# First attention: first scores ahead of the value products, twelve filler products ahead of everything

**Trace summary.** How to read it: one execution, slowest core, us unless ns; L and a number is a source line. 1 busy time by engine, 2 the same in 40 slices (tenths; PEclk the granted TensorE clock), 3 DMA queues, 4 the chain that set the end, 5 groups by cost and what they waited for, 6 DMA issues and landing times.

```text
span 182.2 us, 2552 instructions; the slowest of 8 cores (175.6 to 182.2 us)
## 1 busy us (share of the span) xinstructions
PE 162.8 (89%) x915; PEld 99.8 (55%) x915; DVE 108.1 (59%) x272; ACT 80.1 (44%) x158; POOL 43.1 (24%) x54
## 2 busy tenths in 40 slices
PE   6599999998988899996999768879799999899994
PEld 1286553465734343433345226458647996378993
DVE  0647877045499599983766995136660038676531
ACT  2652548526531523124325111764017585557550
POOL 2016100030075575474572600006000003000000
PEclk9755999999999999999999999999759999999999
DMA  4250000000111201111110200000000000000001
GB/s 104 67 209 0 0 4 0 0 2 0 61 31 29 58 29 48 46 40 32 43 43 18 56 2 0 0 0 4 0 0 0 4 2 0 0 0 4 0 0 58
DMA packets 2332, 4.51 MB, mean 25 GB/s; under 512 B 656, under 2 KB 1296, under 8 KB 2320
## 3 DMA queue, kind: packets, MB, share of 16 engines
q0 software_dynamic: 1024, 2.10, 4.2%
q1 hardware_dynamic: 1008, 1.73, 3.2%
q10 hardware_dynamic: 288, 0.52, 0.9%
HBM read 3.82 MB, written 0.52 MB: 24 GB/s over the span
## 4 chain that ended last, share of the span: by engine, by line
PE 65%; DVE 20%; ACT 5%; DMA 4%; issue 3%; DVEq 2%; ACTq 0%
PE pd L735 12%; PE pd L975 4%; DMA x<-x_dram 4%; PE pq L588 3%; DVE expT L1621 3%; PE pc L602 2%; DVE hot_late L1621 2%; PE pd L602 2%; PE pa L757 2%; PE pq L962 2%; PE pq L882 2%; PE pa L882 2%; PE pq L541 2%; PE pa L521 2%; ACT cells L1246 2%
## 5 line engine op out<-in xcount | busy, mean ns | idle before, releaser
L502 POOL DMA_INDIRECT got<-cell_table,rows_all x32 | 31.5, 984 | 32.6 <-DMA got<-cell_table,rows_all 14.4
L735 PE MATMUL pd<-hot_late,table 128*128 128x512 f16 (+1 forms) x112 | 22.3, 349 | 0.0
L1186 ACT ACTIVATE corner_rows<-pc 128x512 f32<-128x512 f32 x10 | 6.0, 597 | 28.6 <-PE pc L747 25.3
L735 PEld LDWEIGHTS pd<-hot_late,table 128*128 128x128 f16 x112 | 10.6, 98 | 10.1 <-issue 1.6
L1621 DVE TENSOR_SCALAR hot_late<-asked,wts 128x512 f16<-128x512 f16 x48 | 14.2, 365 | 0.3 <-issue 0.3
L1655 DVE TENSOR_TENSOR hot_weighed<-pd,corner_rows 128x512 f32<-128x512 f32 (+1 forms) x11 | 7.0, 640 | 9.7 <-PE pd L735 7.6
L735 PE MATMUL pd<-expT,table 128*128 128x512 f16 x48 | 11.2, 380 | 1.1 <-DVE expT L1621 0.7
L1227 ACT ACTIVATE expT<-pq 128x512 f32<-128x512 f32 x16 | 8.8, 599 | 5.3 <-PE pq L588 5.1
L1621 DVE TENSOR_SCALAR expT<-asked,wts 128x512 f16<-128x512 f16 x32 | 9.4, 364 | 0.0
L735 PEld LDWEIGHTS pd<-expT,table 128*128 128x128 f16 x48 | 4.5, 99 | 6.2 <-DVE expT L1621 0.9
L975 PE MATMUL pd<-got 128*128 128x128 f32 x64 | 7.8, 275 | 0.0
(11 more groups left out here) (333 smaller groups left out, 350.0 us busy)
## 6 DMA issues: line engine op xcount, KB each, us to landing
wts<-weights_dram SPq DMA_DIRECT2D x1, 1006.0 KB, 5.1
x<-x_dram ACTq DMA_DIRECT2D x2, 256.0 KB, 6.0
got<-cell_table,rows_all POOLq DMA_INDIRECT x32
cell_table<-tabS SPq DMA_DIRECT2D x1, 256.0 KB, 2.6
out_dram<-got SPq DMA_DIRECT2D x1, 128.0 KB, 1.7
out_dram<-got SPq DMA_DIRECT2D x2, 64.0 KB, 1.6
wts<-weights_dram SPq DMA_DIRECT2D x1, 96.5 KB, 5.5
wts<-weights_dram SPq DMA_DIRECT2D x1, 71.5 KB, 5.2
```

Of the source, the lines that this page charges most:

```text
L502: nc.gpsimd.indirect_dma_start(got[:, t, k, :], None, table, bass.IndirectOffsetOnAxis(ap=rows_all[:, at:at + 1], axis=0)).then_inc(got_in ...
L735: last = nc.tensor.matmul(to, table16[:, k, part, :], hots(i)[:, k, own], start=k == 0 and part == 0, stop=k == TCHUNKS - 1 and part == PA ...
L1186: return nc.scalar.activation(to, bank, ACT.Copy)
```

**Starting point.**

| | us |
|---|---|
| measured, median of 3 | 184.14 (183.96 to 184.38) |
| profiled execution | 184.0 |
| its span, slowest core (core 0) | 182.2 |
| spans of cores 0 to 7 | 182.2, 175.6, 179.3, 176.9, 178.8, 181.7, 179.8, 177.9 |

**Reference program.**

```python
q = einsum('rc,bcn->bnr', Wq, xf);  k = einsum('rc,bcn->brn', Wk, xf)
v = einsum('rc,bcn->bnr', Wv, xf)
attn = softmax(einsum('bnr,brm->bnm', q, k) / sqrt(32), axis=-1)
out = einsum('cr,brn->bcn', Wp, einsum('bnm,bmr->brn', attn, v)) + x
```

**Patch.** Twelve fillers run ahead of the first product instead of seven. The first scores are issued ahead of the values, and the values stand where two fillers stood, between the first and the second scores. The waits inside each function are unchanged.

```diff
-            warm_up(d1, 7)
+            warm_up(d1, 12)
             l0_qk(0)
             l0_qk(1)
+            l0_scores(0)
             l0_v()
-            l0_scores(0)
-            warm_up(b0, 2)
             l0_scores(1)
             l1_weights()
             warm_up(b0, 1)
```

**Outcome.** The edit cost 1.4% of the run time.

The changed kernel takes 184.89 us, median of 15 runs (183.64 to 187.22); the kernel before took 183.96 us in 15 runs beside it (180.77 to 184.69). The ratio is 1.014, 95% interval 1.010 to 1.018: slower. All ratios, and the spans given over several executions, leave out runs of a kernel that lie well above its fastest; many of the kernel before do, so the medians of all runs are only 0.93 us (0.5%) apart. The profiled execution took 183.97 us.

A forecast was written before the change was run, and what follows sets the result against it. TensorE was taken to bound this stretch, at the low clock on the slowest core. -3.3 + 0.9 = -2.4 us gave 181.7 us; expecting half of the gain gave 183.0 us, range 180.6 to 185.5 us.

The forecast's parts named there:

- a gain of 3.3 us on the slowest core: Head of the kernel: high clock from the first product on, worth up to 5.15 - 1.8 = 3.3 us there.
- a cost of 0.9 us: Values between first and second scores: at 1.87 us they push core 1's third scores from 11.77 to about 12.7 us.
- half of the net gain: Idle stretch before the first scores: one core cooling there sets the time, so half of 2.4 us is expected, giving 183.0 us.
- More fillers give the cores the high clock from the first product on: Idle stretch from 4.1 to 6.3 us: five more fillers, about 0.43 us each, should give more cores the high clock.
- lead of 5.03 us at the third scores: Before the change: core 1 starts the third scores at 11.77 us, the slowest core at 16.80 us.
- The strongest way to the slower side: A core at low clock through scores, values and second scores: these start at about 15.9 us, kernel 185.4 us; slower 0.35.

**Why the prediction was wrong.**

The prediction was 183.0 us, faster, from a gain of 3.3 us on the slowest core, a cost of 0.9 us, and the view that cores that lose their clock in the new idle stretch would cost half of the net gain. Measured was 184.89 us, slower by a ratio of 1.014 (1.010 to 1.018).

The main cause: with the first scores ahead of the values, TensorE idles 2.1 to 2.4 us for ScalarE and VectorE, then does 0.6 us of scores and then the value products, sixteen thin records (32 columns each). All eight cores drop from 2.4 to 1.2 GHz between 10.5 and 13 us and stay there until 15.5 to 18.5 us; the stretch from the first scores to the bound product, a small product of the next layer that waits for the first attention's maxima, grows from 19.83 to 22.67 us in the mean of the cores. With nine filler products in the idle stretch and nothing else changed it is 20.65 us, and the kernel takes 1.000 (0.996 to 1.004) of the time before. The clock costs 2.0 us of the 2.8; the rest, 0.8 us, is the place of the values. The mean core span over 18, 13 and 10 executions tells the same: 178.9 us before, 181.5 us after the change, 179.8 us with the idle stretch filled, with a mean granted clock of 0.981, 0.969 and 0.981.

Point by point:

- *More fillers give the cores the high clock from the first product on.* Right. The four query/key products of core 4, under way from 5.75 us, took 2.12 us after the change, and on no core did they run at the low clock; on core 5 of the kernel before they took 4.16 us. As the values no longer stood ahead of them either, the first scores started at 9.89 us instead of 11.17 in the mean.
- *That is worth 3.3 us on the slowest core.* Too much, and it was taken as lasting to the end. With twelve fillers alone the bound product came 0.9 us earlier in the mean and 1.6 us on the latest core (32.16 against 33.79 us), two cores still lost the clock near 11 us, and two with a fast head lost 3 us to later falls of the clock. That kernel took 0.990 of the time before (0.984 to 0.996), under 2 us. The prediction's lead of 5.03 us at the third scores also compares two chains; by the timelines these scores start at 16.24 and 11.77 us, 4.47 us apart.
- *The values on the path cost 0.9 us.* Right while the clock stays up: with the idle stretch filled, a core that kept the clock took 0.92 us more from the first scores to the bound product than with the values ahead of the scores, and with nine fillers in the values' place it was 0.83 us. Over nine executions with those fillers the typical core lost more, for a part that no trace shows.
- *Some cores lose the clock and keep little; half the gain stays.* This is the step that failed. It treated the loss as an accident of a few cores, although core 4 of the kernel before had lost its clock after thin values and only about 1 us of idle time. It met all eight: the new order put the thin values right behind the new idle stretch, and that cost 2.0 us in the mean, where the prediction still counted a net gain. With the new order and seven fillers it was as bad: 186.09 us.
- *The strongest way to the slower side, 185.4 us: low clock through scores, values and second scores.* The mechanism came true, near that time. It was sized from a core that is already slow at the first product, with second scores at 15.9 us. The cores that fell began fast, so the second scores of the slowest started at 13.57 us, ahead of the 14.53 us of the slowest core before. That the time came out near 185.4 us is partly luck.

The Trainium skill, "TensorE: Matmul & The Clock Gate", section "HAM oscillation — how this bites in real kernels", says that waits between bursts of products throw TensorE back to the low rate, so that each following burst starts slowly. The runs agree in kind: filling the wait gave back 2.0 us. They add that the products behind the wait count too: with scores and nine dense fillers behind it, and the values later, seven of eight cores kept the clock in the one profiled execution of that kernel.

How much of the loss would remain in the changed kernel itself with values that are not thin was not tried, as values in a denser form need another layout. So that idle time and thin products act together is likely and not shown.

**What to carry to other kernels.**

Before work is moved out of a wait of TensorE, look at what the wait becomes: an idle stretch with thin products behind it cost more here through the clock than the order saved, and on all cores at once. Here the values earned twice in their wait, 0.9 us by being off the path and 2.0 us by holding the clock. If the order must change, try fillers in the new wait, and judge a change by the spans and granted clocks of all cores over several executions: in the two profiled ones the slowest span stayed at 182 us while the mean rose by 1.9 us.

**What the runs showed of the hardware.**

- The granted clock of the records reads 1.00 in the first microseconds, while a filler takes 0.43 us there and 0.23 us later (nine in 2.11 us). On core 5 of the kernel before, four query/key products took 4.16 us at a recorded 1.00; on core 0, two took 2.05 us at 0.50. Where no fall was recorded, only the durations tell the level.
- In the first 20 us of the profiled executions the granted clock settles at 0.50 or 1.00; values in between are windows that hold a change. The Trainium skill, "TensorE: Matmul & The Clock Gate", section "What's actually happening", gives the same two states, with the low one as the state at rest. The sixteen value products are the clearest mark: 1.87 us at one level, 3.46 us at the other.
- The clock fell in stretches in which TensorE is shown busy all the time: with the idle stretch filled, core 1 was busy 2.00 of the 2.00 us from 11 to 13 us, most of them with values, and fell at about 13.3 us; core 7 fell at the end of its values.
